# One-hot tables with the tokens' tiles innermost, every left split beside the experts, and a later norm verdict

### What does this kernel compute?

```python
# x: (4, 512, 128); 16 heads of 8; latent 32; 8 experts, top 2, F = 512
xn = layernorm(x)
q = xn @ Wq;  lat = (xn @ Wk + xn @ Wv) @ W_down
k = lat @ W_up_k;  v = lat @ W_up_v
s = clip(q_h @ k_h.T * scale) * exp(-1e-4 * abs(i - j))      # per head, clip at 1e4 before and after
attn = softmax(s) @ v_h;  a = concat_heads(attn) @ Wo
val, idx = top_k(xn @ Wr.T + br, 2);  w = softmax(val)
moe = sum_e w_e * (gelu(xn @ W1[e].T + b1[e]) @ W2[e].T + b2[e])
out = x + a + layernorm(moe + xn) * ln_w + ln_b
```

### What does the change do?

The constants that the tables are compared with come from the host already as bf16 and already repeated, in one new input that lies in a part of `parts` not yet used; the tables have the tokens' tiles innermost. ScalarE's multiply of the tile table stands one batch earlier, and its squares of the last batch stand behind the first copy of tokens. The first round of norm maxima stands ahead of the experts' loop, the join, the check and the decision one to two tiles later. All four batches of left splits stand in the experts' loop.

```diff
-        NORMS_AT, VERDICT_AT, CHECK_AT, FLAG_AT = 3, 5, 6, 8
-        LEFT_AT = (21, 27)
+        NORMS_AT, VERDICT_AT, CHECK_AT, FLAG_AT = 3, 6, 8, 10
+        LEFT_AT = (10, 17, 24, 31)
+        LEFT_STEPS = (0, 1, 3, 4, 6)
-        LEFT_SPLIT_AT = {2: (8, 16, 24, 32, 40), 3: (48, 56, 64, 70, 78)}
...
+        hot_b = parts[:, 1].rearrange("p k a s -> p (k a s)")[:, 0:HOT_WIDE]
+        lanes_b = hot_b[:, 0:P * HOT].rearrange("p (l n) -> p l n", n=HOT)
+        starts_b = hot_b[:, P * HOT:HOT_WIDE].rearrange("p (j n) -> p j n", n=TOP * TILES)
-        lane_hot = places[:, 0:TOP * TILES * P].rearrange("p (n l) -> p n l", l=P)
-        tile_hot = places[...].rearrange("p (n a j) -> p n a j", a=3, j=WORK)
+        lane_hot = places[:, 0:TOP * TILES * P].rearrange("p (c l n) -> p c l n", l=P, n=HOT)
+        tile_hot = places[...].rearrange("p (a j n) -> p a j n", a=3, j=WORK)
...
             sp.dma_start(mend_sb[:], mend).then_inc(fold_in, 16)
+            sp.dma_start(hot_sb, hot).then_inc(hot_in, 16)
             sp.dma_start(panels[:], weights).then_inc(weights_in, 16)
...
-                last = nc.tensor.matmul(ps[:, 1, 0:2 * WORK], lane_hot[:, n, :], tile_hot[:, n, 1:3, :].rearrange("p a j -> p (a j)"),
+                last = nc.tensor.matmul(ps[:, 1, 0:2 * WORK], lane_hot[:, n // HOT, :, n % HOT],
+                                        tile_hot[:, 1:3, :, n].rearrange("p a j -> p (a j)"),
...
             for b in range(1, B):
-                if b == B - 1:
+                if b == 2:
                     act.wait_ge(tiles_hot, 1)
-                    nc.scalar.mul(tile_hot[:, :, 1, :], tile_hot[:, :, 0, :], place).then_inc(tiles_scaled, 1)
+                    nc.scalar.mul(tile_hot[:, 1, :, :], tile_hot[:, 0, :, :], place).then_inc(tiles_scaled, 1)
                 keep_rows(b)
-                square_rows(b)
+                if b < B - 1:
+                    square_rows(b)
...
             keep_tokens(0)
+            square_rows(B - 1)
             widened(0)
...
-            then(nc.vector.tensor_tensor(tile_hot[:, :, 0, :], wide(parts_b[:, 1, :], TOP * TILES), starts_b..., ALU.is_equal), tiles_hot)
+            v.wait_ge(hot_in, 16)
+            then(nc.vector.tensor_tensor(tile_hot[:, 0, :, :], wide(parts_b[:, 1, :]), starts_b, ALU.is_equal), tiles_hot)
...
-                nc.vector.tensor_tensor(lane_hot[:, n:n + HOT, :], parts_b[:, 0, n:n + HOT].unsqueeze(2).to_broadcast([P, HOT, P]),
-                                        counting_b[:].unsqueeze(1).to_broadcast([P, HOT, P]), ALU.is_equal).then_inc(lanes_hot, 1)
+                nc.vector.tensor_tensor(lane_hot[:, n // HOT, :, :], parts_b[:, 0, n:n + HOT].unsqueeze(1).to_broadcast([P, P, HOT]),
+                                        lanes_b, ALU.is_equal).then_inc(lanes_hot, 1)
...
+            norm_maxima(0)
             for n in range(WORK):
...
-                if n == NORMS_AT - 1:
-                    norm_maxima(0)
...
-                    if start <= n < start + 5:
-                        split_left(b, n - start)
+                    if n - start in LEFT_STEPS:
+                        split_left(b, LEFT_STEPS.index(n - start))
...
-                    for b, units in LEFT_SPLIT_AT.items():
-                        if n in units:
-                            split_left(b, units.index(n))
```

More of the change, by code:

```diff
@@ L64 @@
 HOT = 8
+HOT_WIDE = P * HOT + WORK * TOP * TILES
 UNIT = 2 * S
@@ L73 @@
 for _name, _wide in (("wq", D), ("wo", D), ("b_router", EXPERTS), ("ln_w", D), ("ln_b", D), ("below", P),
-                     ("counting", P), ("place", 1), ("earlier", EXPERTS * EXPERTS), ("tile_of", TOP * TILES), ("starts", WORK),
+                     ("place", 1), ("earlier", EXPERTS * EXPERTS), ("tile_of", TOP * TILES), ("starts", WORK),
                      ("head_ones", NORM_ROWS), ("ranking", EXPERTS)):
@@ L77, with build @@
     REST_WIDE += _wide
-def build(nc, x_tiles, chain, w_up, w_router, rest, weights, decay, fold, mend, out):
+def build(nc, x_tiles, chain, w_up, w_router, rest, hot, weights, decay, fold, mend, out):
     with ExitStack() as ctx:
@@ L93, in build @@
         rest_sb = sb("rest_sb", [P, REST_WIDE])
-        wq_cols, wo_sb, b_router, ln_w, ln_b, below, counting, place, earlier, tile_of, starts, head_ones, ranking = (
+        wq_cols, wo_sb, b_router, ln_w, ln_b, below, place, earlier, tile_of, starts, head_ones, ranking = (
             rest_sb[:, a:z] for a, z in REST.values())
@@ L141, in build @@
         parts_b = sb("parts_b", [P, 2, TOP * TILES], bf16)
-        counting_b = sb("counting_b", [P, P], bf16)
-        starts_b = sb("starts_b", [P, WORK], bf16)
         tile_of_b = sb("tile_of_b", [P, TOP * TILES], bf16)
@@ L166, in build @@
         parts = sb("parts", [P, 2, 3, PARTS, S], bf16)
+        hot_b = parts[:, 1].rearrange("p k a s -> p (k a s)")[:, 0:HOT_WIDE]
+        hot_sb = hot_b.bitcast(fp32)
+        lanes_b = hot_b[:, 0:P * HOT].rearrange("p (l n) -> p l n", n=HOT)
+        starts_b = hot_b[:, P * HOT:HOT_WIDE].rearrange("p (j n) -> p j n", n=TOP * TILES)
         inv_fast = sb("inv_fast", [P, QT, GROUP, 1])
@@ L174, in build @@
         places = panel.rearrange("p a w -> p (a w)").bitcast(bf16)
-        lane_hot = places[:, 0:TOP * TILES * P].rearrange("p (n l) -> p n l", l=P)
-        tile_hot = places[:, TOP * TILES * P:TOP * TILES * (P + 3 * WORK)].rearrange("p (n a j) -> p n a j", a=3, j=WORK)
+        lane_hot = places[:, 0:TOP * TILES * P].rearrange("p (c l n) -> p c l n", l=P, n=HOT)
+        tile_hot = places[:, TOP * TILES * P:TOP * TILES * (P + 3 * WORK)].rearrange("p (a j n) -> p a j n", a=3, j=WORK)
         squares = xnT[:].bitcast(bf16).rearrange("p (n s) -> p n s", s=S)
@@ L204, in build @@
         x_in = [sem(f"x_in{b}") for b in range(B)]
+        hot_in = sem("hot_in")
         chain_in, rest_in, fold_in, weights_in, decay_in = (
@@ L296, in _ @@
             nc.gpsimd.tensor_copy(ones_b[:], head_ones).then_inc(casts_ready, 1)
-            nc.gpsimd.tensor_copy(counting_b[:], counting).then_inc(casts_ready, 1)
             nc.gpsimd.tensor_copy(tile_of_b[:], tile_of).then_inc(casts_ready, 1)
-            nc.gpsimd.tensor_copy(starts_b[:], starts).then_inc(casts_ready, 1)
             pool.wait_ge(xn_ready, TILES // 2)
@@ L490, in _ @@
                         stack_rows(0, kind)
-                for b, tile in enumerate(LEFT_AT):
-                    if pair == (tile + 5) // 2:
+                for b, tile in enumerate(LEFT_AT[:2]):
+                    if pair == (tile + 8) // 2:
                         sp.wait_ge(rows_clear, b + 1)
@@ L510, in _ @@
                     stack_rows(b, KEYS)
-                    if b >= len(LEFT_AT):
+                    if b >= 2:
                         stack_rows(b, LEFT)
@@ L1054, in _ @@
             then(nc.vector.scalar_tensor_tensor(parts_b[:, 0, :], tile_f[:], ROUNDER, slot_f[:], ALU.subtract, ALU.subtract))
[L1057 to L1061, removed]
+            wide = lambda ap: ap.unsqueeze(1).to_broadcast([P, WORK, TOP * TILES])
+            v.wait_ge(casts_ready, 2)
+            v.wait_ge(hot_in, 16)
+            then(nc.vector.tensor_tensor(tile_hot[:, 0, :, :], wide(parts_b[:, 1, :]), starts_b, ALU.is_equal), tiles_hot)
+            nc.vector.tensor_tensor(tile_hot[:, 2, :, :], tile_hot[:, 0, :, :], wide(tile_of_b[:]), ALU.mult).then_inc(tiles_hot, 1)
             for n in range(0, TOP * TILES, HOT):
-                nc.vector.tensor_tensor(lane_hot[:, n:n + HOT, :], parts_b[:, 0, n:n + HOT].unsqueeze(2).to_broadcast([P, HOT, P]),
-                                        counting_b[:].unsqueeze(1).to_broadcast([P, HOT, P]), ALU.is_equal).then_inc(lanes_hot, 1)
+                nc.vector.tensor_tensor(lane_hot[:, n // HOT, :, :], parts_b[:, 0, n:n + HOT].unsqueeze(1).to_broadcast([P, P, HOT]),
+                                        lanes_b, ALU.is_equal).then_inc(lanes_hot, 1)
             v.wait_ge(source_psum, 1)
@@ L1324 @@
     place = np.arange(S, dtype=np.float64)
-    lanes, counting = np.arange(P, dtype=np.float32), np.arange(P, dtype=np.float32)
+    lanes = np.arange(P, dtype=np.float32)
     experts = np.arange(EXPERTS)
@@ L1328 @@
         wq=by_dim(wq), wo=wo, b_router=spread(b_r), ln_w=spread(ln_w), ln_b=spread(ln_b),
-        below=np.triu(np.ones((P, P), np.float32), 1), counting=spread(-counting), place=lanes[:, None],
+        below=np.triu(np.ones((P, P), np.float32), 1), place=lanes[:, None],
         earlier=spread((experts[None, :] < experts[:, None]).astype(np.float32)),
@@ L1335 @@
     at = np.arange(S, dtype=np.float32)
+    hot = np.concatenate([np.repeat(-lanes, HOT), np.repeat(np.arange(WORK) * P, TOP * TILES)]).astype(np.float32)
+    hot = (hot.view(np.uint32) >> 16).astype(np.uint16).view(np.float32)
     arrays = {
@@ L1341 @@
         "rest": np.concatenate([columns[name] for name in REST], axis=1),
+        "hot": np.broadcast_to(hot, (P, HOT_WIDE // 2)),
         "weights": np.concatenate([
```

### What does the profiler show before the change?

The page is one execution under the profiler, slowest core; times in us unless marked ns, Lnnn a source line. Parts: engine busy times, 40 slices in busy tenths (PEclk is TensorE's granted clock), DMA queues, the critical chain, the costliest instruction groups (busy, mean ns, idle before and its releaser), DMA issues.

```text
span 264.7 us, 5027 instructions
## 1 busy us (share of the span) xinstructions
PE 222.7 (84%) x1673; PEld 123.0 (46%) x1673; DVE 192.4 (73%) x447; ACT 196.4 (74%) x372; POOL 185.7 (70%) x190
## 2 busy tenths in 40 slices
PE   0795378949999999998898789989877999989973
PEld 0482147839999999996122112222211232232312
DVE  2867964866776587764777987778888897878752
ACT  2558737606667566678999889989977989899961
POOL 9170048946988675697799999999689999994000
PEclk9999979979999999999999999999999999999999
DMA  6995001611225336643551048301590001010011
GB/s 198 465 430 210 1 20 32 220 40 50 72 71 162 88 83 179 200 115 94 141 150 33 25 129 224 92 20 32 161 235 23 20 1 43 1 40 4 0 40 46
DMA packets 18045, 27.73 MB, mean 105 GB/s; under 512 B 3024, under 2 KB 15216, under 8 KB 17632
## 3 DMA queue, kind: packets, MB, share of 16 engines
q1 hardware_dynamic: 15408, 22.47, 25.8%
q0 software_dynamic: 2272, 4.66, 7.3%
q10 hardware_dynamic: 336, 0.25, 0.4%
HBM read 13.27 MB, written 4.65 MB: 68 GB/s over the span
## 4 chain that ended last, share of the span: by engine, by line
PE 50%; ACT 21%; DVE 15%; issue 11%; DMA 2%; DVEq 0%; ACTq 0%
ACT shared L933 16%; PE ps L657 12%; PE ps L646 12%; PE ps L725 7%; PE ps L710 6%; DVE ps L1198 4%; PE ps L566 2%; PE ps L737 2%; DMA wvl<-w_router 2%; DVE shared L1083 2%; PE ps L635 2%; PE ps L584 1%; PE ps L687 1%; PE ps L585 1%; PE ps L558 1%
## 5 line engine op out<-in xcount | busy, mean ns | idle before, releaser
L933 ACT ACTIVATE shared<-ps 128x1024 f32<-128x1024 f32 x128 | 120.7, 1037 | 11.6 <-DVE ps L1198 8.4
L1198 DVE TENSOR_TENSOR ps<-ps,mend_sb 128x256 f32<-128x256 f32 (+1 forms) x128 | 69.5, 559 | 23.5 <-PE ps L710 21.2
L349 POOL DMA_INDIRECT shared<-xn_scr,source_i x39 | 46.4, 1190 | 35.2 <-DVE source_i L1068 15.7
L725 PE MATMUL ps<-shared,v_sb 128*9 128x512 f32 x512 | 66.9, 594 | 2.7 <-DVE out_heads L1205 1.8
L897 ACT ACTIVATE shared<-ps,shared 128x128 f32<-128x128 f32 x156 | 44.5, 368 | 23.6 <-PE ps L646 18.8
L710 PE MATMUL ps<-stacked 64*128 64x512 bf16 x256 | 47.6, 385 | 11.2 <-ACT shared L933 8.6
L1083 DVE COPY shared<-panels 128x1156 f32 x39 | 38.0, 974 | 15.5 <-DVE y_rows L1120 9.0
L710 PEld LDWEIGHTS ps<-stacked 64*128 64x128 bf16 x256 | 12.3, 92 | 77.6 <-ACT shared L933 62.8
L646 PE MATMUL ps<-shared 128*128 128x128 f32 x312 | 42.4, 280 | 1.3 <-ACT shared L904 1.3
L657 PE MATMUL ps<-shared 128*128 128x128 f32 x312 | 42.1, 278 | 0.0
L646 PEld LDWEIGHTS ps<-shared 128*128 128x128 f32 x312 | 38.9, 196 | 1.9 <-ACT shared L904 1.7
(11 more groups left out here) (163 smaller groups left out, 245.2 us busy)
## 6 DMA issues: line engine op xcount, KB each, us to landing
stacked<-parts SPq DMA_DIRECT2D x72, 128.0 KB
panels<-weights SPq DMA_DIRECT2D x1, 4624.0 KB, 18.7
y_scr<-y_rows SPq DMA_DIRECT2D x19, 128.0 KB
x_sb<-x_tiles SPq DMA_DIRECT2D x4, 256.0 KB, 4.7
xn_scr<-x_sb SPq DMA_DIRECT2D x1, 1024.0 KB, 9.9
xnT<-x_tiles SPq DMA_DIRECT2D x1, 1024.0 KB
fold_sb<-fold SPq DMA_DIRECT2D x1, 768.0 KB, 7.5
out<-panels SPq DMA_DIRECT2D x3, 256.0 KB, 2.1
```

Source lines behind the costliest of these rows:

```text
L349: nc.gpsimd.indirect_dma_start(x_rows[:, i % X_SLOTS, :], None, xn_scr, bass.IndirectOffsetOnAxis(ap=source_i[:, i:i + 1], axis=0)).then_i ...
L725: last = nc.tensor.matmul(ps[32 * g:32 * g + VW, OUT_BANK, :], v_sb[:, b * QT + tile, h, :], probs_fast[:, duo % DUO_SLOTS, g // 2, g % 2, :],
L933: nc.scalar.activation(probs_fast[:, duo % DUO_SLOTS, couple, :, :], ps[:, score_bank(n):score_bank(n) + 2, :], ACT.Exp).then_inc(fast_pro ...
L1198: nc.vector.tensor_tensor(both, both, mend_sb[:, mends].unsqueeze(1).to_broadcast([P, 2, mends.stop - mends.start]), ALU.mult).then_inc(fa ...
```

### How fast was the old version?

| What | us |
|---|---|
| median of three runs (lowest, highest) | 267.64 (266.66, 268.74) |
| the profiled execution's own time; its span | 266.52; 264.7 |
| busy: PE, DVE, ACT, POOL | 222.7, 192.4, 196.4, 185.7 |
| two tile tables (L1059, L1061), each | 1.46 |
| four lane tables (L1063) together | 4.6 |
| five steps of the left splits, four batches together (L1131, L1136, L1139, L1142, L1145) | 4.0 + 2.8 + 4.2 + 4.0 + 3.0 |
| verdict's join (L1102 to L1107), first start to last end | 55.81 to 56.73 |
| experts' first widening; first exponential on the chain of waits | 39.98; 126.83 |

### What was expected?

Bounds: one-hot tables before the experts, TensorE's wait for the verdict in them, exponentials waiting behind VectorE in attention. Sum 2.5 + 5 + 2.5 - 1 = 9 us, from 267.6 to 258.5 us, range 253.5 to 264.

### Did it help?

Faster: a run takes 2.5% less time than it did.

The changed kernel takes 260.47 us (median of ten runs, 258.87 to 262.44) against 267.60 us (266.55 to 268.74): a ratio of 0.9749, 95% interval 0.9716 to 0.9782, faster. In three later rounds the same kernel gave 0.9766 (0.9682 to 0.985).

A forecast was written before the change was run, and what follows sets the result against it.

The forecast's parts named there:

- the later verdict: Experts: two tiles more, norm maxima out of the loop, let VectorE's join finish before TensorE asks; about 5 us back.
- the experts 2.5 us earlier: Before the experts: one-hot tables fall from 7.5 to about 4.3 us, placing matmuls start from about 29.7, experts 2.5 us earlier.
- I charge 1 us: Experts: the left splits moved there must fit into VectorE's gaps between panel copies; a cost of 1 us.
- gain in attention: Attention: two batches of left splits leave VectorE, so ScalarE's exponentials wait less behind its mending; 2.5 us.
- worst case named: Strided tables take TensorE and VectorE as long or longer, four splits delay panel copies: 267 us; within 1% given 0.09.

### Why was the prediction right in its time, and two of its steps wrong?

The main cause of the measured gain, 267.60 to 260.47 us, is the later verdict. It was forecast as 5 us and is 5.0 in the traces: from the fifth to the tenth Gelu the kernel took 14.9 us before and 9.9 after. TensorE's wait of 3.82 us for the verdict is gone and the widening behind it takes 1.06 instead of 1.91 us. With the verdict alone put back, that stretch took 15.7 us, the lag was still 6.4 us at the first exponential, and the kernel rose from 0.9766 to 0.9877 of the time before (intervals 0.9682 to 0.985 and 0.9829 to 0.9925; that of the first measurement, 0.9716 to 0.9782, lies clear of the second), about 3 us. So the traces give the verdict 5 us and the times 3; no run put the one-hot tables back as a whole to set their share beside it. The reason was right: VectorE's join needed a few microseconds more than TensorE gave it, and two tiles of 1.9 us each were enough, but only just. The join ended no earlier (57.06 us, before 56.73), and TensorE's transposes started at 57.12.

The step "the experts 2.5 us earlier", from one-hot tables laid out for VectorE, failed. It was right that VectorE's six tables would fall from 7.5 to about 4.3 us (4.1 measured) and that the matmuls which place the slots by them would start at about 29.7 (28.9). The pace for this, 0.66 ns an element, was that of a copy of f32; that the tables' bf16 operations with two inputs took 0.65 was partly luck. It left the matmuls' own 2.24 us as they were, and put strided operands only into the width of the range. They take 4.52 us. They start every 0.134 us instead of every 0.065, and at both levels of the clock: in the first trace of the changed kernel 0.133 to 0.142 us apart while the granted clock was 1.00, until 32 us, and 0.133 to 0.141 at 0.50 after it. The culprit is the operand that is streamed, 78 columns at 64 bytes from each other. With that operand's table alone in the old layout the spacing was 0.064 us, though the weights stayed strided, and the kernel fell to 0.9576 of before (some 1.5 us of that by the start of the tenth Gelu; the rest came later and is in part unexplained). With the weights' table alone in the old layout the spacing stayed at 0.134. The weights' stride seems hidden rather than free: the 0.065 us of the kernel before was measured at a granted clock of 0.50, and at 1.00 the run with strided weights alone took mostly 0.060 to 0.066 us, where matmuls of 80 streamed columns with adjacent weights took 0.035. No run isolates this. The rest of the lead went to the clock: from 33 to 37 us it was granted at 0.50 and from 41 to 46 at 0.66, where the kernel before had 0.60 and 1.00. So the fourth batch's last projections took 1.91 instead of 1.02 us, and ScalarE's squares of that batch, which the prediction had named as a limit, still stood ahead of the first Gelu; then the second tile's widening took 2.07 instead of 1.16 us. The first Gelu came 0.7 us earlier and the fifth not at all.

The Trainium skill's "VectorE: DVE Perf Modes", section "Mode 2×_1P — pack two bf16 into one 32-bit read", says that two 16-bit values are handled at a time if they lie side by side and aligned. By that rule the tables agree: 0.65 ns an element with the tokens' tiles innermost, 1.17 before. The Trainium skill's "Advanced Engine Details and Errata", section "SBUF Cachelines", says that SBUF is read in lines of 16 bytes and that taking a new line at each access costs time. By that rule the streamed operand agrees, 0.134 against 0.064 us; the weights, 16 bytes from column to column, would pay too, which the spacings at a granted clock of 1.00 point to (0.062 us, against 0.035 for 80 columns with adjacent weights) and those at 0.50 do not show.

The step "I charge 1 us" for the splits beside the experts failed: from the tenth Gelu to the first exponential the kernel took 58.36 us before and 62.65 after, 4.3 more. The gain in attention was larger than the 2.5 us forecast as well, 3.1 us from the first to the last exponential, so moving the splits nearly cancels out: with only the last two batches' splits back in attention and the first two at their old tiles, the kernel took 0.9792 of before, against 0.9766 beside it. The forecast looked for the cost in VectorE's gaps between panel copies. Most of it is a wait in a DMA queue instead. The new tiles of the splits made two groups of six transfers fall due at once; they held the queue for 7.65 us, the store behind them was late, and VectorE waited 2.04 us for it, with TensorE's tiles disturbed until the end of the stage. With one group issued two pairs of tiles later, the first exponential came 2.9 us earlier and the kernel took 0.9612 of before. The other 1.4 us were not traced to a cause.

That the time still came out near the forecast is in part luck: 2.5 + 5 + 2.5 - 1 = 9 us were forecast (267.6 less 9 is 258.6, not the 258.5 written); the pair of traces shows -0.1 + 5.0 + 3.1 - 4.3 and 0.5 behind the last exponential, 4.3 us with rounding, and the medians 7.1. The two terms that failed erred to the same side, by 2.6 and 3.3 us; attention and what lies behind it gave back 1.1. The 2.8 us between the traces and the medians are in no trace, so the traces settle the order of the parts, and their sizes to some 3 us. The worst case named, strided tables on TensorE and split steps that delay panels, was half there: both costs came, but the verdict's gain stood.

### What carries over to other kernels?

When a layout is changed so that one engine reads or writes it faster, cost the next reader's access as well: here two tables that VectorE made 1.3 us faster cost TensorE 2.3 us, and half of the new layout was better than all of it. A check that one engine waits for on another's result belongs as far behind the work as its reader allows. When work is moved to other steps of a loop, look at what its completion triggers in each queue: two groups of transfers that fall due at the same step can hold a store that the loop itself waits for. And a pace read at one granted clock says little of the other: 0.065 us a matmul, read at 0.50, hid what the weights' layout seems to cost at 1.00.

### What did the runs show of the hardware that was not expected?

Thirty-two matmuls of 128x128 by 128x78 in bf16 came every 0.134 us with the streamed columns 64 bytes apart, at a granted clock of 1.00 as of 0.50, and whether or not the weights' columns were 16 bytes apart. With the streamed columns adjacent they came every 0.065 us at 0.50, with either weights, and about every 0.062 us at 1.00 with the strided weights, where matmuls of 80 columns with adjacent weights came every 0.035 us. VectorE's comparison of 1024 bf16 elements took 2.04 us with the constant read at every eighth element, 1.22 us with it adjacent and the other operand repeated along the innermost dimension, and 0.68 us with all adjacent there. The granted clock fell to 0.50 in both kernels near 32 us: before, at 32.8, behind an idle of 3.80 us on TensorE, and after, at 32.0 and 31.3 in its two traces, in the middle of the busy placing matmuls, 0.63 us of idle having gone before them. In the kernel before it was back at full by 37 us, in the changed one low for most of the time up to 46; what decides this was not tried.
